# Maxima in four 64x64 tiles and scores head by head in two row tiles, in a two-layer cross-attention and expert kernel

## The edit

A head's rows now stand on 64 partitions of its own (8 features x 8 slots: six terms, a slot of shift rows and a slot of mask rows), so that the two heads of a pair are two row tiles. A maxima step makes two pairs: four matmuls of 64 rows, each for one head, to 56 partitions at 0 or 64 and to one of two adjacent banks; one reduce takes both banks. There are 12 steps for a batch, one a chunk, on a single pair of banks, behind the weighing. A chunk is 128 keys (the last 92), made by sixteen matmuls of 56 columns, a head's to its own bank. The split maxima are turned by one transpose in chunk 9, copied to SBUF by ScalarE and stored into the rows of the queries by two DMAs of ScalarE's queue. The mask of layer 0 is loaded twice, and the ones and mask rows are laid by more DMAs.

```diff
-CH, CK = 12, 125
+CH, CK = 12, 128
...
-SHIFT_ROW = TERMS * 2 * A
-MASK_ROW = SHIFT_ROW + 3
-ROWS = MASK_ROW + 3
+GROUP = 8
+SIDE = GROUP * A
+SHIFT_SLOT, MASK_SLOT = TERMS, TERMS + 1
 NK, NX = 3, 3
-RING_START, RING_STEPS = 29, 25
+STEPS, AHEAD, ROWS_AT = 12, 5, 9
+BF16_ONES = 1.0019378662109375
+MASK_LIMIT = 1e30
 QB = 4
 RG = 8
 QA = QB * S
+
+
+def slot(first, side, i0=0, i1=3):
+    start = SIDE * side + GROUP * i0 + first
+    return slice(start, SIDE * side + GROUP * (i1 - 1) + first + 1, GROUP)
+
+
+def keys(c):
+    return min(CK, S2 - CK * c)
...
-        bank = [es.enter_context(nc.psum_tensor(f"bank{i}", [P, 512], F32)) for i in range(4)]
+        ring = es.enter_context(nc.psum_tensor("ring", [P, 2, 512], F32))
+        bank = [ring[:, 0, :], ring[:, 1, :]] + [es.enter_context(nc.psum_tensor(f"bank{i}", [P, 512], F32))[:, :]
+                                                 for i in (2, 3)]
...
             def max_at(b, n):
-
-                if b == 0:
-                    return n
-                if n < 4:
-                    return 25 + n if b == 1 else RING_START + RING_STEPS * (b - 2) + (20 + n if n < 2 else 21 + n)
-                return RING_START + RING_STEPS * (b - 1) + n - 4
-
-            def turn_at(b):
-
-                if b == 0:
-                    return 24
-                return RING_START + RING_STEPS * (b - 1) + (22 if b < B - 1 else 20)
-
-            RING_ALL = turn_at(B - 1) + 1
+                return STEPS * b + n
+
+            RING_ALL = STEPS * B
 
             def max_steps(b, c):
 
-                if c < 10:
-                    return [(b + 1, 4 + 2 * c + i) for i in range(2) if b + 1 < B]
-                return [(b + 2, 2 * (c - 10) + i) for i in range(2) if b + 2 < B]
+                if b == 0 and c < AHEAD:
+                    return [(1, 2 * c), (1, 2 * c + 1)]
+                b1, n = divmod(STEPS * (b + 1) + AHEAD + c, STEPS)
+                return [(b1, n)] if b1 < B else []
...
+            def ring_at(k):
+                return wide[0] if k < STEPS and k % 2 else ring
+
             def max_scores(pe, b, n, masked):
 
-                th, p, k = n // PAIRS, n % PAIRS, max_at(b, n)
+                th, i, k = n // 4, n % 4, max_at(b, n)
                 if n == 0:
-                    pe.wait_ge(s[f"mask_rows_in{b % NK}"], 16 * (b // NK) + 16 if L == 0 else 16)
+                    pe.wait_ge(s[f"mask_rows_in{b % NK}"], 32 * (b // NK) + 32 if L == 0 else 32)
                     if b < NK:
-                        pe.wait_ge(s[f"ones_in{b}"], 16)
-                if p == 0:
+                        pe.wait_ge(s[f"ones_in{b}"], 48)
+                if i == 0:
                     pe.wait_ge(s[f"stacked{th}"], 16 * TERMS * (b + 1))
                 if b == QB and n == 0:
                     pe.wait_ge(s["q_far_stacked"], 16 * TERMS)
-                if k >= 2:
+                    pe.wait_ge(s["q_ones_far"], 96)
+                if k >= STEPS:
+                    pe.wait_ge(s["ring_done"], k)
+                elif k >= 2:
                     pe.wait_ge(s["ring_done"], k - 1)
                 cols = slice(TK * th, TK * th + TK)
-                rows = MASK_ROW if masked else ROWS
-                i = nc.tensor.matmul(bank[k % 2][0:TR, 0:TK], q_all[0:rows, p, 2 * S * b:2 * S * b + 2 * S],
-                                     k_stack[0:rows, b % NK, p, cols], start=True, stop=not masked)
+                dst = ring_at(k)
+                if masked and i == 0:
+                    wait_mask(pe, b, th)
+                for pp in range(2):
+                    for h in range(2):
+                        side, q0 = slice(SIDE * h, SIDE * h + SIDE), S * (2 * b + h)
+                        m = nc.tensor.matmul(dst[64 * pp:64 * pp + S, h, 0:TK], q_all[side, 2 * i + pp, q0:q0 + S],
+                                             k_stack[side, b % NK, 2 * i + pp, cols], start=True, stop=not masked,
+                                             skip_group_check=masked)
                 if masked:
-                    if p == 0 or n == 4:
-                        wait_mask(pe, b, th)
-                    i = nc.tensor.matmul(bank[k % 2][0:TR, 0:TK],
-                                         ident_q[:, 0:2, :].rearrange("k h q -> k (h q)"),
-                                         mask_sb[:, b % 2, cols], start=False, stop=True)
-                i.then_inc(s["ring_filled"], 1)
-
-            def shift_rows(k):
-                return bank[k % 2][SHIFT_ROW:SHIFT_ROW + 3, 0:4 * TR].bitcast(BF16)
-
-            def max_rows(pe, b):
-
-                k = turn_at(b)
+                    for h in range(2):
+                        m = nc.tensor.matmul(dst[0:64 + S, h, 0:TK],
+                                             ident_m[:, :, :].rearrange("k c q -> k (c q)")[:, 0:64 + S],
+                                             mask_sb[0:S, b % 2, cols], start=False, stop=True, skip_group_check=True)
+                m.then_inc(s["ring_filled"], 1)
+
+            def shift_turned(c):
+                return wide[c % 2][0:6 * PAIRS // 2, 0, 4 * TR:512].bitcast(BF16)[:, 0:64 + S]
+
+            def turn_shift(pe, b, c):
+
                 pe.wait_ge(s["shift_lo_ready"], b + 1)
-                pe.wait_ge(s["ring_done"], k - 1)
-                for p in range(PAIRS):
-                    i = nc.tensor.transpose(shift_rows(k)[:, TR * p:TR * p + TR], m_part[:, p, :], ident_b[0:TR, 0:TR])
-                i.then_inc(s["ring_filled"], 1)
+                return nc.tensor.transpose(shift_turned(c), m_part[0:64 + S, :, :, :].rearrange("q h t i -> q (h t i)"),
+                                           ident_b[0:64 + S, 0:64 + S])
 
             def scores(pe, b, c, masked):
 
                 if c == 0:
-                    pe.wait_ge(s["ring_done"], turn_at(b) + 1)
+                    pe.wait_ge(s["shift_in"], 32 * (b + 1))
                 if CH * b + c >= 2:
                     pe.wait_ge(s["exp_ready"], CH * b + c - 1)
                 elif c == 1:
                     pe.wait_ge(s["k_f_ready"], 9)
-                if masked and c % 4 == 0:
-                    wait_mask(pe, b, c // 4)
-                rows = MASK_ROW if masked else ROWS
-                for half in range(2):
-                    for n in range(4):
-                        p = 4 * half + n
+                if c == ROWS_AT + 2 and b + 1 < B:
+                    pe.wait_ge(s["shift_copied"], b + 2)
+                if masked and c in (0, 3, 7):
+                    wait_mask(pe, b, (c + 1) // 4)
+                for p in range(PAIRS):
+                    for h in range(2):
+                        side, q0 = slice(SIDE * h, SIDE * h + SIDE), S * (2 * b + h)
                         i = nc.tensor.matmul(
-                            wide[c % 2][0:CK, half, TR * n:TR * n + TR],
-                            k_stack[0:rows, b % NK, p, CK * c:CK * c + CK], q_all[0:rows, p, 2 * S * b:2 * S * b + 2 * S],
-                            start=(n == 0), stop=(n == 3 and not masked), skip_group_check=True)
-                    if masked:
-                        i = nc.tensor.matmul(wide[c % 2][0:CK, half, 0:4 * TR],
-                                             mask_sb[:, b % 2, CK * c:CK * c + CK],
-                                             ident_q[:, :, :].rearrange("k h q -> k (h q)"),
+                            wide[c % 2][0:keys(c), h, S * p:S * p + S],
+                            k_stack[side, b % NK, p, CK * c:CK * c + keys(c)], q_all[side, p, q0:q0 + S],
+                            start=(p == 0), stop=(p == PAIRS - 1 and not masked), skip_group_check=True)
+                if masked:
+                    for h in range(2):
+                        i = nc.tensor.matmul(wide[c % 2][0:keys(c), h, 0:4 * TR],
+                                             mask_sb[SIDE * h:SIDE * h + S, b % 2, CK * c:CK * c + keys(c)],
+                                             ident_q[SIDE * h:SIDE * h + S, :, :].rearrange("k h q -> k (h q)"),
                                              start=False, stop=True, skip_group_check=True)
+                if c == ROWS_AT and b + 1 < B:
+                    i = turn_shift(pe, b + 1, c)
                 i.then_inc(s["scores_ready"], 1)
...
                     scores(pe, b, c, masked)
-                    if c == CH - 1 and b + 1 < B:
-                        max_rows(pe, b + 1)
-                    if steps:
-                        max_scores(pe, *steps[0], masked)
                     project_ahead(pe, b, c)
-                    if steps:
-                        max_scores(pe, *steps[1], masked)
+                    for step in steps[:-1]:
+                        max_scores(pe, *step, masked)
                     if c > 0:
                         weigh(pe, b, c - 1)
                     elif b > 0:
                         weigh(pe, b - 1, CH - 1)
+                    for step in steps[-1:]:
+                        max_scores(pe, *step, masked)
```

(114 more changed lines are left out.)

109 lines of the change are left out of this document (49 added, 60 removed).

## The computation

```python
# both layers, per batch and head (layer 1 scales after the mask)
scores = -einsum('bhqd,bhkd->bhqk', Q, K) / sqrt(8) + mask      # 16 x 16 x 56 x 1500
attn   = softmax(scores, axis=-1)
ctx    = einsum('bhqk,bhkd->bhqd', attn, V)
x = x + tanh(g_xattn[l]) * ctx            # layer 1: ctx @ Wout.T
x = x + tanh(g_ffn[l]) * experts(layernorm(x))
```

## Where the time went without the edit

| what | value |
|---|---|
| median of 3 runs | 1225.84 us (1220.05 to 1231.8) |
| the profiled execution | 1220.41 us, span 1217.8 us |
| TensorE matmul busy, whole span | 1070.9 us (88%) |
| VectorE busy | 770.5 us (63%) |
| ScalarE busy | 622.3 us (51%) |
| 200 to 300 us: TensorE, VectorE, ScalarE busy | 99.10, 72.11, 63.65 us |
| 200 to 300 us: granted TensorE clock, DMA share | 1.00, 0.60 |
| one reduce of a maxima step (L524), mean of 768 | 677 ns |
| one weight load of the scores (L372), mean of 3072 | 138 ns |
| one scores matmul (L372), mean of 3072 | 227 ns |

### One profiled run, no edit

How to read it: one execution, slowest core, us unless ns; L and a number is a source line. 1 busy time by engine, 2 the same in 40 slices (tenths; PEclk the granted TensorE clock), 3 DMA queues, 4 the chain that set the end, 5 groups by cost and what they waited for, 6 DMA issues and landing times. The chain is left out here.

```text
span 1217.8 us, 29266 instructions
## 1 busy us (share of the span) xinstructions
PE 1070.9 (88%) x12104; PEld 741.0 (61%) x12104; DVE 770.5 (63%) x1412; ACT 622.3 (51%) x877; POOL 315.1 (26%) x312
## 2 busy tenths in 40 slices
PE   3259999999999999499965899999999999938998
PEld 2136777777777777245542677777777777824554
DVE  5748777777777774534466777777777777543443
ACT  3025666666666655134441666666666665613443
POOL 5344322433224300300032433234332331010000
PEclk7678999999999999599986999999999999966999
DMA  9966866466654520122157744443444422011221
GB/s 229 198 144 154 177 154 126 116 144 154 156 126 117 138 74 3 36 72 93 62 117 194 194 125 132 131 126 103 128 133 127 125 78 78 3 36 40 89 73 39
DMA packets 111392, 138.23 MB, mean 114 GB/s; under 512 B 16049, under 2 KB 98378, under 8 KB 110812
## 3 DMA queue, kind: packets, MB, share of 16 engines
q1 hardware_dynamic: 109614, 135.77, 43.9%
q0 software_dynamic: 624, 0.17, 0.2%
q10 hardware_dynamic: 1022, 0.40, 0.2%
HBM read 55.86 MB, written 0.67 MB: 46 GB/s over the span
## 5 line engine op out<-in xcount | busy, mean ns | idle before, releaser
L524 DVE TENSOR_REDUCE mx<-bank 112x1 f32<-112x500 f32 x768 | 502.6, 677 | 220.0 <-PE bank L336 218.7
L509 ACT ACTIVATE e_sb<-wide 125x896 f32<-125x896 f32 x384 | 352.2, 918 | 258.4 <-PE wide L372 258.4
L336 PE MATMUL bank<-shared,q_all 102*112 102x500 bf16 x768 | 296.4, 393 | 54.0 <-DMA q_all<-e_sb 20.5
L372 PE MATMUL wide<-q_all,shared 102*125 102x112 bf16 x3072 | 256.9, 227 | 0.7 <-DVE q_all L548 0.7
L769 POOL TENSOR_TENSOR k_f<-k_f,k_hi 128x500 f32<-128x500 f32 x96 | 112.9, 1176 | 473.2 <-ACT k_f L485 473.2
L372 PEld LDWEIGHTS wide<-q_all,shared 102*125 102x125 bf16 x3072 | 208.7, 138 | 30.1 <-DVE q_all L548 1.0
L391 PE MATMUL bank<-e_sb,v_sb 125*32 125x168 f32 x3072 | 190.4, 319 | 6.5 <-issue 6.0
L1079 DVE TENSOR_TENSOR shared<-shared 128x448 f32<-128x448 f32 x128 | 79.5, 625 | 122.5 <-PE wide L1049 105.2
L336 PEld LDWEIGHTS bank<-shared,q_all 102*112 102x112 bf16 x768 | 100.9, 132 | 89.8 <-issue 38.4
L1067 ACT ACTIVATE shared<-bank,b_sb 128x448 f32<-128x448 f32 x128 | 80.5, 634 | 112.7 <-PE bank L1038 103.1
L391 PEld LDWEIGHTS bank<-e_sb,v_sb 125*32 125x32 f32 x3072 | 61.1, 108 | 119.9 <-issue 97.6
(11 more groups left out here) (134 smaller groups left out, 609.1 us busy)
## 6 DMA issues: line engine op xcount, KB each, us to landing
shared<-k_hi SPq DMA_DIRECT2D x288, 125.0 KB, 3.1
shared<-k_mid SPq DMA_DIRECT2D x192, 125.0 KB, 3.1
ctx_sb<-in_ctx_t SPq DMA_DIRECT2D x30, 750.0 KB, 4.8
shared<-k_lo SPq DMA_DIRECT2D x96, 125.0 KB, 3.8
shared<-in_fw SPq DMA_DIRECT2D x32, 256.0 KB, 2.6
shared<-gate_scratch SPq DMA_DIRECT2D x16, 448.0 KB, 3.5
mask_sb<-in_mask SPq DMA_DIRECT2D x54, 109.4 KB
shared<-in_mask SPq DMA_DIRECT2D x4, 1312.5 KB, 25.5
```

The costliest lines, as they stand in the source:

```text
L336: i = nc.tensor.matmul(bank[k % 2][0:TR, 0:TK], q_all[0:rows, p, 2 * S * b:2 * S * b + 2 * S], k_stack[0:rows, b % NK, p, cols], start=Tru ...
L372: i = nc.tensor.matmul(wide[c % 2][0:CK, half, TR * n:TR * n + TR], k_stack[0:rows, b % NK, p, CK * c:CK * c + CK], q_all[0:rows, p, 2 * S ...
L509: nc.scalar.activation(e_sb[0:CK, c % 3, :].rearrange("p (h n) -> p h n", h=2), wide[c % 2][0:CK, :, 0:4 * TR], ACT.Exp, scale=scale_e)\
L524: nc.vector.tensor_reduce(out=mx[:, b % 2, n // PAIRS, n % PAIRS:n % PAIRS + 1], in_=bank[k % 2][0:TR, 0:TK], axis=AX, op=ALU.max).then_in ...
```

## Measured

Slower: a run takes 11.1% more time than it did.

The changed kernel took 1361.43 us (median of 4, 1358.33 to 1366.2) against 1225.59 us before (median of 4): the ratio is 1.111, 95% interval 1.1047 to 1.1174. It is 136 us slower, and above the forecast range of 1100 to 1265 us around 1167.

The account below looks back on a forecast made before the run. The prediction took TensorE to set the pace of the batch loop; 1225.84 us less 31 for maxima and scores, less 36 for the batch turns, plus 8 for the layer starts gave 1167 us, range 1100 to 1265.

Parts of the forecast that it names:

- TensorE sets the pace: Batch loop: TensorE is the limit, busy 99 of 100 us in a steady stretch, against VectorE 72 and ScalarE 64.
- The maxima: Each chunk: two pairs share a pass of 500 columns, saving about 0.21 us, less 0.09 for each of two added passages.
- The scores: Each chunk: sixteen matmuls in two overlapping row tiles, 0.05 us off 0.50 for 56 columns instead of 112.
- The case that it feared: Scores: weight loads of two row tiles do not overlap, adding 0.42 us, 161 in all, total 1347; slower given 0.22.
- The batch turn: Chunk that turns the maxima: one transpose, a copy and early DMAs replace eight transposes, saving 1.2 us, 36 in 30 turns.
- The start of each layer: Layer starts: shift rows by DMA and five chunks with two maxima steps on one buffer lose 4 us a layer.

## Afterwards

### Why the prediction was wrong

Some words first. A chunk is 128 of a batch's 1,500 keys (125 before the change), twelve to a batch. The fold is VectorE's last reduce of a batch's row maxima, and a period is the time from one batch's fold to the next's; a plain chunk is one without a wait. The turn is the place in a batch where its successor's maxima are transposed and handed on.

**What made the kernel slower.** The matmuls did not. The cause is the new handover of the row maxima to the next batch's scores: ScalarE copies them and issues two small DMAs, in program order ahead of the activations of the keys for which TensorE's next projection waits. ScalarE was held for 1.54 us and TensorE for 2.30 us at such a turn, and after that the clock stood at 1.2 instead of 2.4 GHz (granted 0.50), so that the chunk with the wait and the two behind it took 5.04, 3.36 and 2.39 us instead of 1.80. In a kernel whose mask rows were already issued ahead of the keys, changing only the order of ScalarE's work, keys first, took the time from 1334.22 to 1215.68 us (1.0887 and 0.9933 of the kernel before); with the DMAs issued by SyncE instead it went from 1361.43 to 1284.17 us. The second cause, in layer 0, is the queue of SyncE: mask rows issued behind eighteen key DMAs, for maxima that now start three chunks earlier. Issuing the mask rows first gave 27 us by itself, and 79 us (1284.17 to 1205.44) once the shift DMAs were SyncE's. Both edits together, called the mended kernel below, gave 1205.44 us, 0.9846 of the kernel before (0.9803 to 0.989).

**What bounds the loop.** The prediction said that TensorE sets the pace of the batch loop, and that held in plain chunks. It did not hold at the batch turn after the change, where TensorE waited for ScalarE.

**The maxima.** The prediction took 0.21 us off a chunk for the second pass of 500 columns and charged 0.18 for two more passages between tile shapes (0.09 each; the rows that it read give 0.30 less 0.22, 0.08). Measured, maxima and projection together, passages included, went from 0.96 us (251.22 to 252.18 in the kernel before) to 0.95 (0.33 and 0.62): if the pass saved was worth its 0.21 us, passages took 0.20 of it, against 0.18 charged. The four tiles do run side by side: four matmuls of 500 columns took 0.33 us, passage included, where one took about 0.21. VectorE's reduce of 1,000 columns took 1.199 us against 1.2 forecast and was hardly a limit: TensorE waited for it 7.3 us from 760 to 1180 us. The Trainium skill, TensorEngine Tiling (Array Packing), Key Properties, says that a change of tiling mode drains TensorE. The trace agrees: the weight loads stood idle for 0.22 us ahead of each set of scores, with nothing awaited.

**The scores.** The prediction took 0.05 off 0.50 us, an estimate that no row gave; they went to 0.31. This term was too small by 0.14 us a chunk, 54 us in 384 chunks, on the good side. The case that it feared, row tiles whose weight loads do not overlap, did not happen: sixteen loads spanned 0.27 us. With the scores made by eight matmuls of 128 rows and the rest as in the mended kernel, scores took 0.41 us and the kernel 1224.09 instead of 1205.44 us. So of 0.19 us, 0.10 came with the row tiles, worth 19 us in the whole kernel, and 0.09 without them, from a cause that the prediction did not name: weight loads of 128 columns, which the chunks of 128 keys bring. A rule that fits this second part is in the Trainium skill, TensorE: Matmul & The Clock Gate, Weight-path perf modes: the fast weight load is on when there are 128 weights in a type other than fp32. The traces agree, though no row names the mode: eight loads spanned 0.54 us at 125 columns (102 rows), 0.46 at 92 (128 rows) and 0.41 at 128 (128 rows), sixteen half-height ones 0.42 at 92 columns and 0.27 at 128.

**The batch turn.** This step failed. The prediction took back 1.2 us a turn, 36 us in 30 turns, because one transpose, a copy and DMAs "issued two chunks ahead" of the scores that need them replace eight transposes and a wait. The chunk with the transpose did become cheap: 1.94 us (855.16 to 857.10) where such a chunk took 3.37. But the step looked at when the rows must land, and not at what stands behind the copy and the DMAs in ScalarE's order, the keys that TensorE needs one chunk later. A batch of layer 1 had cost about 1.6 us beyond twelve plain chunks (25.6 less 12 x 2.0); it came to 5.9 (27.5 less 12 x 1.80), and to 8.8 where the period was 30.4. In the mended kernel it was 1.6 again (23.2 less 21.6), so even then nothing was taken back over a batch: in layer 1 TensorE then waited 15.4 us, 39 times from 700 to 1020 us, for activations of the keys that ScalarE makes behind its exponentials, about 1.2 us a batch. The clock's part was left out of the sum altogether. The period of 27.5 us is 4.3 us longer than that of the mended kernel; the wait accounts for 1.8 us of that (2.30 against 0.48), and the other 2.5 us fit the work at 1.2 GHz from 860 to about 867 us. In a period of 30.3 us the low clock lasted from about 914.5 to 928 us behind a wait of 2.27 us. Why it lasted twice as long there was not tried.

**The start of each layer.** It was charged with 4 us a layer and cost 13 up to the first fold; with the first period, which holds the five chunks with two maxima steps that the prediction named, it cost 15 us in layer 0 and 19 in layer 1. The prediction did not look at SyncE's queue: the constant rows (ones) of the queries are issued at 62.80 us, behind the keys and the mask, so that the first maxima start at 67.70 instead of 52.64 us. In the mended kernel with these rows issued earlier the first fold came at 71.13 us, as before the change, and the kernel was no faster (1208.92 against 1205.44 us), for the next batch's keys stand behind DMAs of ones that take 16.6 us to issue, and the period after the first fold grew from 45.1 to 56.1 us. What fewer of these would be worth was not tried.

**Point estimate and outcome.** The faster matmuls were real, but showed in the whole time only when the handovers were mended. The prediction's strongest case for a slower kernel, weight loads that do not overlap (1347 us), came near the measured time by coincidence: the trace does not show its mechanism.

### What to carry to other kernels

Where a change hands work to another engine or queue, write down what stands behind it in that engine's order and who waits for that, not only when the new work's own result is due; a DMA issue is time on the engine that issues it. Price a wait of the engine that sets the pace at more than its length, if its clock falls behind such waits in the trace: here a wait that grew by 1.8 us cost 4.3 us a batch, and 7.2 where the clock stayed low longer. And when steps are moved ahead, check the last queued transfer that each of them needs, since it does not move by itself.

### What the runs showed of the hardware

- Two DMAs of 2.6 KB each took 1.54 us to issue, and ScalarE ran nothing meanwhile. The Trainium skill, DMA: Bandwidth & Descriptors, Issuing engines are not separate DMA queues, calls the time to start a DMA usually small relative to the DMA itself; here the issue was long enough to hold up TensorE.
- Bf16 weight loads of 128 columns were faster than those of 125 or 92: eight spanned 0.41 us against 0.54 (125 columns, 102 rows) and 0.46 (92 columns, 128 rows); in two row tiles sixteen spanned 0.27 us against 0.42 at 92 columns.
- After an idle time of 2.30 us at full clock TensorE was granted 0.51 and 0.50 from 860 to 866 us, and behind one of 2.27 us 0.50 from about 914.5 to 928 us; waits of 0.35 to 0.48 us in the kernels with the handover mended left it at 1.00.
- Pairs of DMAs of 117 KB that lay constant rows on five partitions each held SyncE for 3.49 and 8.18 us, where one of 125 KB of keys takes 0.6 us in the loop; three DMAs of keys right behind them took 7.77 us. Why was not tried.
